# Bounds of attention scores as fp32r products, and the gate's tanh in another buffer

## What was changed

The bounds and the parts of the queries are written as fp32r, so that the two bound products are fp32r too. The width of each key dimension is enlarged by 2^-9 of the larger of top and minus low, with two more operations of VectorE, each followed by a settling wait (`link`; `step` counts without waiting). The tanh moves from `q_sign` into the self queries' high and low parts, with a wait for their transfers in front of a phase's first gate.

```diff
+ROUNDING = 2.0 ** -9
...
+        k_size = sb("k_size", [P, 1])
+        bounds = sb("bounds", [P, 2, 48], F32R)
+        q_sign = sb("q_sign", [P, 2, T], F32R)
-        bounds = sb("bounds", [P, 2, 48])
-        q_sign = sb("q_sign", [P, 2, T])
...
-        gate_tanh = q_sign[:].rearrange("p i t -> p (i t)")
+        gate_tanh = q_parts[SELF][:].bitcast(F32).rearrange("p i t -> p (i t)")
...
-            pool.memset(bounds[:], 0.0).then_inc(preset, 1)
+            pool.memset(bounds[:].bitcast(F32), 0.0).then_inc(preset, 1)
...
                     if i:
                         spare_read(act, (F, "gate", i - 1))
+                    else:
+                        act.wait_ge(q_placed[SELF], PLACE_Q * job_number(F + 1, SELF))
...
-                link(dve.tensor_tensor(width, top, low, ALU.subtract))
+                step(dve.tensor_tensor(width, top, low, ALU.subtract))
+                link(dve.scalar_tensor_tensor(k_size[:], low, -1.0, top, ALU.mult, ALU.max))
+                link(dve.scalar_tensor_tensor(width, k_size[:], ROUNDING, width, ALU.mult, ALU.add))
```

## The program it belongs to

```python
q = heads(ln(x) @ Wq + bq); k = heads(src @ Wk + bk); v = heads(src @ Wv + bv)   # 16 heads of 8
att = einsum('bhqd,bhkd->bhqk', q, k) / sqrt(8)
y = einsum('bhqk,bhkd->bhqd', softmax(att), v)
x = x + tanh(g_xattn) * (y @ Wp + bp)
# layer 0's experts: silu(gate) * up, 8 experts of 256, the best two of them weighted
gu = einsum('th,eih->tei', ln(x), w13); act = silu(gu[..., :256]) * gu[..., 256:] * combine[:, :, None]
x = x + tanh(g_ffn) * einsum('tei,ehi->th', act, w2)
```

## The kernel as it stood

| | |
|---|---|
| time, median of 3 runs | 727.86 us (727.52 to 729.48) |
| profiled execution | 728.57 us, span 726.6 us |
| granted TensorE clock, mean | 0.936 |
| PE busy | 602.6 us, 83% |
| ACT busy | 504.0 us, 69% |
| DVE busy | 352.2 us, 48% |

### One profiled run, no edit

One profiled execution on the slowest core, in us unless ns is written; L12 is line 12 of the kernel. 1 busy time (PEld: TensorE's weight loads), 2 busy tenths in 40 slices (PEclk: granted clock), 3 DMA queues, 4 the chain that ended last, 5 costly groups with the idle time before them and its releaser, 6 DMA issues. The chain is left out here.

```text
span 726.6 us, 16235 instructions
## 1 busy us (share of the span) xinstructions
PE 602.6 (83%) x6711; PEld 333.8 (46%) x6711; DVE 352.2 (48%) x1071; ACT 504.0 (69%) x610; POOL 11.6 (2%) x32
## 2 busy tenths in 40 slices
PE   2758896899989998798887978899978999778755
PEld 1434452456535554344443445456634565334334
DVE  6542360565515754447534574267532675213355
ACT  2429885766798558798576884876678756898821
POOL 3000000000000000000000000000000000000000
PEclk9979997999999999899889997999999999999975
DMA  5365131003020030120401012000300011100000
GB/s 179 82 216 150 52 112 60 2 1 131 8 63 1 2 137 33 24 81 2 143 15 53 30 48 95 9 1 2 136 33 2 1 75 63 34 2 1 2 7 7
DMA packets 30173, 38.11 MB, mean 52 GB/s; under 512 B 10408, under 2 KB 26374, under 8 KB 30086
## 3 DMA queue, kind: packets, MB, share of 16 engines
q1 hardware_dynamic: 29510, 35.30, 14.7%
q0 software_dynamic: 576, 1.57, 0.6%
HBM read 6.77 MB, written 0.52 MB: 10 GB/s over the span
## 5 line engine op out<-in xcount | busy, mean ns | idle before, releaser
L749 ACT ACTIVATE probs<-score_ps 128x1536 f32<-128x1536 f32 (+1 forms) x448 | 432.4, 1012 | 135.2 <-PE score_ps L1272 112.1
L1303 PE MATMUL acc<-probs,vo 128*9 128x256 f32 (+1 forms) x3328 | 231.1, 394 | 20.4 <-ACT probs L749 10.3
L1272 PE MATMUL score_ps<-qo,ko 32*128 32x256 f32 (+1 forms) x1664 | 109.6, 338 | 41.8 <-ACT probs L749 32.3
L1303 PEld LDWEIGHTS acc<-probs,vo 128*9 128x9 f32 (+1 forms) x3328 | 72.9, 91 | 113.9 <-issue 39.3
L1272 PEld LDWEIGHTS score_ps<-qo,ko 32*128 32x128 f32 (+1 forms) x1664 | 64.8, 189 | 113.2 <-ACT probs L749 76.8
L1473 PE MATMUL spare<-xT,w13T 128*128 128x256 f32 x256 | 71.8, 404 | 5.3 <-DVE y L1074 3.3
L992 DVE STREAM_TRANSPOSE turned<-acc 128x512 f32<-128x512 f32 x24 | 17.2, 716 | 97.6 <-PE acc L1303 93.2
L1473 PEld LDWEIGHTS spare<-xT,w13T 128*128 128x128 f32 x256 | 43.5, 189 | 27.4 <-issue 9.0
L1076 DVE SCALAR_TENSOR_TENSOR y<-spare,combine,y 128x128 f32<-128x128 f32 x112 | 34.0, 346 | 22.2 <-PE spare L1499 14.6
L1478 PE MATMUL spare<-w2T,hidT 128*128 128x128 f32 x256 | 36.4, 285 | 2.0 <-DVE hidT L1204 1.8
L814 ACT ACTIVATE q_sign<-spare 128x512 f32<-128x512 f32 x32 | 19.0, 595 | 26.2 <-PE spare L1473 26.2
(11 more groups left out here) (183 smaller groups left out, 509.2 us busy)
## 6 DMA issues: line engine op xcount, KB each, us to landing
ko<-kp_cross SPq DMA_DIRECT2D x26, 800.5 KB, 5.5
raw<-in_L_ffn_w_weight SPq DMA_DIRECT2D x12, 256.0 KB, 3.0
qo<-qp_cross SPq DMA_DIRECT2D x24, 128.0 KB, 2.1
cx<-in_ctx SPq DMA_DIRECT2D x4, 384.0 KB
qo_self<-qp_self SPq DMA_DIRECT2D x12, 128.0 KB, 2.3
ko_self<-kp_self POOLq DMA_DIRECT2D x12, 128.0 KB, 2.6
qo<-zeros SPq DMA_DIRECT2D x8, 128.0 KB, 2.2
xs<-in_x SPq DMA_DIRECT2D x4, 128.0 KB, 3.1
```

Source lines behind the costliest of these rows:

```text
L749: act.activation(dst, src, ACT.Exp, scale=SCALE).then_inc(probs_ready, 1)
L1272: mm = pe.matmul(score_ps[0:keys, at:at + nq], k_op[rows, PAIR * g + n, kt * P:kt * P + keys], q_op[rows, PAIR * g + n, q0:T], start=(n == ...
L1303: mm = pe.matmul(acc[32 * i:32 * i + D + 1, T * n + q0:T * n + T], v_op[0:keys, kt, h, :], probs[0:keys, k % PROBS, at:at + nq], start=(kt ...
```

## Timing with the edit

New time over old: 0.9855, so faster.

The kernel after took 717.45 us, median of 6 runs (715.74 to 720.33), against 728.24 us for the kernel before, also 6 runs. The ratio is 0.9855 with a 95% interval of 0.9829 to 0.9881: 10.8 us faster, where 724.3 us had been forecast with a range from 720 us. The 12 runs of both have a median of 719.3 us. One execution further down, of 727.33 us, is left out of its kernel's median and ratio as a slow one, over 1.5% above the fastest of that kernel.

A forecast was written before the change was run, and what follows sets the result against it. The kernel was taken to alternate between TensorE (busy 83%) and ScalarE around the change. From 727.9 us, 5.0 us of gain from the products and 1.4 us of added operations gave 724.3 us, range 720 to 729 us.

The forecast's parts named there:

- The time of the pair itself: Two bound products, 12 times: 0.3 us for the fp32r pair in place of 1.0, 8.4 us less over 12.
- the estimate from other products: Bound pair priced from the keys' fp32r and experts' f32 products: 0.15 us per 256 fp32r columns, 8.4 us saved.
- How much of it reaches the end: VectorE's waits for the bound pair: 60% of the gain reaches the end, 5.0 us; activations cover part.
- The two added operations of VectorE: At the width: about 0.35 us each time, 4.2 us over 12, a third counted, 1.4 us.
- Terms 2 and 3: Bound pair's gain reaching the end, 5.0 us, and VectorE's added width operations, 1.4 us of cost.
- The tanh's new place: Tanh on a tile of the same shape: costs nothing; its new wait is for transfers the phase's scores already needed.
- The way to the other side: Activations cover the bound products everywhere, VectorE's additions all delay the experts' products: 732 us; slower was given 0.10.
- failed range test: At the bounds: the wider tested width fails the range test, costing tens of microseconds; held for unlikely.

The follow-up runs named there:

- the first comparison: The kernel after, unchanged, against the kernel before, 6 runs each: 717.45 us against 728.24 us, ratio 0.9855 (0.9829 to 0.9881).
- the second: The kernel after, unchanged, measured once more against the kernel before, with a second trace: 720.04 us, ratio 0.9885 (0.9851 to 0.9918).

## Looking back

### Why the prediction was wrong

The direction was right, the size was not: 3.6 us of gain were forecast and 8.2 to 10.8 us measured, and the time lay below the range in the first comparison and at its edge in the second.

**Main cause.** The two bound products of each of 12 jobs went from f32 to fp32r. With everything of the change kept and only these products read as f32 again, the kernel took 728.9 us, 1.0011 of the kernel before (0.9986 to 1.0035), so the products' form is the whole of the effect to within that interval. It acts in two ways: at the 12 jobs themselves it gains 6.3 us with the added operations paid, and by taking instructions out of TensorE's program it gains 2.8 us at one stop near 544 us. Together they are 9.1 us, between the two measured gains. The first was forecast as 3.6 us, the second was not in the sum.

1. *The time of the pair itself.* Each product has one record (entry of the trace) in place of two. The pair is busy 7.4 us over the 12 jobs in place of 15.6, and the estimate from other products (8.4 us saved) was good. The page FP8 and Floating Point Precision of the Trainium skill, section TensorE Precision Notes, gives four passes through the array for true fp32 and has "FP32 reduced precision" read 4-byte values and truncate them. The traces agree in that the f32 pair costs more, 1.03 us against 0.40 us on the chain at the last job, but they show two records to one and not four passes.

2. *How much of it reaches the end.* The prediction counted 60%, 5.0 us, on the thought that activations cover part of the wait. This step was too low. When the two traces are aligned by ScalarE's activations, which are the same in both, the kernel after gains 0.34 to 0.67 us on the kernel before at every one of the first 11 jobs and 0.63 us on the chain at the 12th, 6.3 us in all with the added operations already paid. Without their 0.56 us that is 6.9 us, about 80% of the 8.4 us. Every job had a gain, in both traces of the kernel after. The prediction also took VectorE's 12.0 us of waits for those of 8 places; by the view of waits they are 7.

3. *The two added operations of VectorE.* They were sized at 4.2 us, a third of it on the path, 1.4 us. They take 152 and 159 ns, with one settling wait more than before, as the subtraction no longer has one. The traces show 0.56 us of delay, all at the first two jobs, and 0.01 us or less at the nine others compared; without them the kernel took 717.4 us, which is no measurable difference. Terms 2 and 3 together make 6.3 us in place of the 3.6 us forecast.

4. *The term that was missing: where TensorE's instructions lie.* The rest, 2 to 4.5 us beyond the 6.3, had no place in the sum at all. Near 544 us the kernel before stands still for 2.79 us in the middle of 16 value products, where the profile shows nothing that they wait for, while one 16 KB packet of an instruction queue comes in; after the change the stop is at another product and lasts 1.26 us. ScalarE waits 3.91 and 0.62 us for scores there before and 0.37 and 1.34 us after, 2.8 us less. Two runs show that the position in the program decides it. With two products of one column added ahead of each pair, which restore the old number of instructions but not the old time, the stop came back to the old product with 2.69 us and the kernel took 722.97 us, although the jobs kept 5.6 us. With 106 such products added at the start of the kernel *before*, in time that TensorE waits anyway, the stop fell to 1.20 us at the very product of the kernel after and the kernel took 722.95 us, 0.9915 of before (0.989 to 0.994), with no work removed; of these 5.3 us, 2.6 to 3.0 us remain when runs of like clock are compared. The number of 106 was worked out ahead of that run: 212 instructions are 44 fewer modulo 256, and 11 jobs take out 4 each. The traces bear it out: 10,367 products and weight loads lie ahead of the point where TensorE goes on in seven of them, and 10,623, which is 256 more, in the one with the 106 products. The page Vector Engine (DVE) Microarchitecture Reference of the Trainium skill, section Why there are multiple struct shapes, has every instruction at 64 bytes; as an estimate from that, a block of 16 KB would hold 256 of them, and the step of 256 agrees with it.

5. *The tanh's new place* costs nothing that can be measured, as forecast: it is part of the run at 728.9 us. It was not tried alone.

6. *The way to the other side*, 732 us with the additions of VectorE on the path and the products covered, did not come true, and no sign of a failed range test, which would have run the exact maximum, is seen: TensorE has exactly the 24 products fewer that the bounds explain.

What stays open: the two comparisons of the same kernel differ by 2.6 us (717.45 and 720.04 us), and their traces have mean clocks of 0.940 and 0.931 with the half-clock stretches in different places. How what lies beyond the 9.1 us divides between stalls in other places and these stretches can't be told from the runs; only the stall near 544 us is settled. Near it the clock stays at 1.00 behind the short stop and has a mean of 0.55 to 0.73 behind the long one, in all eight traces; what share of the gain that carries is not separated.

### What to carry to other kernels

A small f32 product that a chain of engines waits for was worth 80% of its estimated difference here when it was made fp32r: price it by what the chain shows at that place (here 1.03 us to 0.40 us) and discount it only where a wait on another engine is seen to end later. When the number of instructions changes on an engine that has little slack, look in the page before for idle time under "issue" in the middle of a run of equal products and compare it with the packets of the instruction queues. An edit can move such stops: here that was worth 2.8 us, 0.4%, so a change of half a per cent should be compared with a version that has the same number of instructions. Look at the granted clocks of the runs on both sides before a difference of medians is read. Align two traces by one engine's unchanged instructions; it separates fixed steps from those that differ from run to run.

### What the runs showed of the hardware that was not expected

- TensorE stood still for 2.79, 2.78, 2.69 and 2.10 us in four kernels, and for 1.26 (1.34 in a second trace), 1.09 and 1.20 us in three others, at one of two products. Which of the two depended only on how many instructions lay ahead in its program: the stop came where 10,367 products and weight loads, or 256 more, had started. It went on 2.2 to 2.9 us after a packet of 16 KB in an instruction queue started.
- Behind each of the four long stops the granted clock fell, to a mean of 0.55 to 0.73 over the next 6.3 to 6.4 us; behind the short ones it stayed at 1.00.
- Adding 212 instructions to an engine at the start of the kernel before made it 5.3 us faster by the medians, 2.6 to 3.0 us at like clocks.
- Two operations of 152 and 159 ns with one settling wait more, 12 times, cost 0.56 us in the end on an engine that is busy half of the time, not 4.2.
